# ScalarE takes the rounding of the gated products and the copy of V, and the batch loop is written out

### What is the reference?

```python
x = x + (relu(x @ Wd_b.T + bd) @ Wu_b.T + bu)          # Wd_b, Wu_b: per batch, from cond
xn = gamma_a * rmsnorm(x) + beta_a
q, k, v = split(xn @ W_q.T), split(xn @ W_k.T), split(xn @ W_v.T)
x = x + alpha_a * (softmax(scale * q @ k.T) @ v).merge() @ W_o.T
y = gamma_f * rmsnorm(x) + beta_f
x = x + alpha_f * ((silu(y @ gate_w.T) * (y @ hidden_w.T)) @ out_w.T + out_b)
```

### Which lines change?

ScalarE, in place of VectorE, rounds `act` to its high part (32 times), right after the product, and copies V for batches 1 to 3 (6 times; the first batch's copy stays on VectorE). On all five engines, the sync engine included, the loop over the batches becomes a Python loop, so every batch has its own instructions, with constants where registers stood.

```diff
@@ ScalarE @@
                 def s_hid(b, f):
+                    sc.wait_ge(act_ready, FC * b + f + 1)
+                    if f >= 2:
+                        sc.wait_ge(outc_done, (FC - 1) * b + f - 1)
+                    nc.scalar.copy(acts[:, 0, f % 2, :], act[:, f % 2, :]).then_inc(act_hi, 1)
                     if f == 1:
...
+                def s_vcopy(f, first, i):
+                    if first:
+                        return
+                    sc.wait_ge(v_ready, 2 * f + i + 1)
+                    nc.scalar.copy(vaug[:, 2 * i:2 * i + 2, :, 0:DH],
+                                   ps[:, 4 + i, :].rearrange("p (t h d) -> p t h d", t=2, h=NH)).then_inc(v_copied, 1)
@@ VectorE @@
                 def s_vcopy(f, first, i):
+                    if not first:
+                        return
                     dve.wait_ge(v_ready, 2 * f + i + 1)
...
                     nc.vector.tensor_tensor(act[:, f % 2, :], ps[:, 5, :], sg[:], ALU.mult).then_inc(act_ready, 1)
-                    dve.wait_ge(act_ready, FC * b + f + 1)
-                    nc.vector.tensor_copy(acts[:, 0, f % 2, :], act[:, f % 2, :]).then_inc(act_hi, 1)
@@ every engine (TensorE's loop shown) @@
-                with pe.Fori(0, B - 1) as b:
+                for b in range(B - 1):
                     body(b, True)
                 body(B - 1, False)
@@ operands indexed by the batch, one of several @@
-            return conds[:, kind, bass.ds(2 * b + c, 1)]
+            return conds[:, kind, 2 * b + c:2 * b + c + 1]
```

More of the change, by code:

```diff
@@ L346, in load_x @@
                 def load_x(f):
-                    sp.dma_start(xnat[:], x[bass.ds(f, 1)].rearrange("b (t p) d -> p (b t) d", p=P)).then_inc(x_loaded, 16)
+                    sp.dma_start(xnat[:], x[f:f + 1].rearrange("b (t p) d -> p (b t) d", p=P)).then_inc(x_loaded, 16)
                 def load_dw(f, m, loaded):
                     for e in range(2):
-                        src = dw_scr[m, bass.ds(2 * f + e, 1)].rearrange("o c r n -> r (o c) n")
+                        src = dw_scr[m, 2 * f + e:2 * f + e + 1].rearrange("o c r n -> r (o c) n")
                         dst = dwl[e:P:2, m * D:(m + 1) * D].rearrange("p (c n) -> p c n", c=2)
@@ L414, in body @@
                     sp.sem_inc(passed_s, 1)
-                    sp.dma_start(out[bass.ds(b, 1)].rearrange("b (t p) d -> p (b t) d", p=P), onat[:]).then_inc(out_stored, 16)
+                    sp.dma_start(out[b:b + 1].rearrange("b (t p) d -> p (b t) d", p=P), onat[:]).then_inc(out_stored, 16)
                     sp.wait_ge(out_stored, 16 * b + 16)
@@ L482, in _ @@
                     turns(0, entries(s))
-                with sp.Fori(0, B - 2) as b:
+                for b in range(B - 2):
                     body(b, True, True)
@@ L841, in s_hid @@
                         for c in range(DC):
-                            nc.scalar.activation(xb[:, c, :], xb[:, c, :], ACT.Identity, bias=aob[:, bass.ds(b, 1), c]).then_inc(bias_added, 1)
+                            nc.scalar.activation(xb[:, c, :], xb[:, c, :], ACT.Identity, bias=aob[:, b:b + 1, c]).then_inc(bias_added, 1)
                 def s_xcopy(f, first):
@@ L878, in step @@
                             at_half(2 * s + j // 2)
-                front = {"late": s_late, "xcopy": s_xcopy, "qksplit": s_qksplit, "relu": s_relu, "squares": lambda f, first: squares(xn, xr, x1_ready, f, x1_sq),
+                front = {"late": s_late, "xcopy": s_xcopy, "qksplit": s_qksplit, "relu": s_relu, "vcopy": s_vcopy,
+                         "squares": lambda f, first: squares(xn, xr, x1_ready, f, x1_sq),
                          "step": lambda f, first, s: step(f, s), "scores": lambda f, first, s: step(f, s)}
@@ L911, in _ @@
                 first_front(front)
-                with sc.Fori(0, B - 1) as b:
+                for b in range(B - 1):
                     body(b, True)
@@ L1092, in s_back_rows @@
                     for c in range(DC):
-                        nc.vector.scalar_tensor_tensor(yn[:, c, :], xb[:, c, :], gamma38[:, bass.ds(2 * b + c, 1)], ps[:, 7, :],
+                        nc.vector.scalar_tensor_tensor(yn[:, c, :], xb[:, c, :], gamma38[:, 2 * b + c:2 * b + c + 1], ps[:, 7, :],
                                                        ALU.mult, ALU.mult).then_inc(yn_scaled, 1)
@@ L1164, in _ @@
                 first_front(front)
-                with dve.Fori(0, B - 1) as b:
+                for b in range(B - 1):
                     body(b, True)
@@ L1255, in _ @@
                 first_front(front)
-                with pool.Fori(0, B - 1) as b:
+                for b in range(B - 1):
                     body(b, True)
```

### What does the profiler show before the change?

The page is one execution under the profiler, slowest core; times in us unless marked ns, Lnnn a source line. Parts: engine busy times, 40 slices in busy tenths (PEclk is TensorE's granted clock), DMA queues, the critical chain, the costliest instruction groups (busy, mean ns, idle before and its releaser), DMA issues.

```text
span 601.2 us, 7926 instructions
## 1 busy us (share of the span) xinstructions
PE 517.0 (86%) x2535; PEld 284.7 (47%) x2535; DVE 358.6 (60%) x632; ACT 246.3 (41%) x438; POOL 122.3 (20%) x112
## 2 busy tenths in 40 slices
PE   6898668489989879989898899898979998986896
PEld 4565446211334457743245577333356762213684
DVE  1454444387676667777765677786756777723322
ACT  2455525212565331155752312557613117682311
POOL 0311442330121012232300122324001220000131
PEclk9999758655899979999999699999997999998799
DMA  9998333950013840010149200100591001000001
GB/s 292 368 391 300 108 128 114 239 120 2 1 46 115 220 95 1 2 36 1 53 138 233 48 1 0 35 1 1 165 232 21 1 0 37 2 1 0 1 0 35
DMA packets 43445, 53.80 MB, mean 89 GB/s; under 512 B 5856, under 2 KB 40416, under 8 KB 41504
## 3 DMA queue, kind: packets, MB, share of 16 engines
q1 hardware_dynamic: 42768, 52.61, 29.3%
q0 software_dynamic: 576, 0.79, 0.6%
q10 hardware_dynamic: 80, 0.13, 0.1%
HBM read 37.62 MB, written 15.73 MB: 89 GB/s over the span
## 4 chain that ended last, share of the span: by engine, by line
PE 55%; issue 18%; DVE 11%; DMA 8%; POOL 3%; ACT 3%; SPq 1%; DVEq 0%; POOLq 0%; ACTq 0%
PE ps L723 11%; PE ps L646 9%; PE ps L673 7%; DVE negmax L1036 5%; PE ps L728 5%; PE ps L705 4%; PE ps L663 4%; PE ps L501 3%; DMA dd_in<-in_L_cond_Wdd 2%; PE ps L709 2%; DMA dw_scr<-dw_out 2%; PE ps L512 1%; DMA kst<-qk_scr 1%; DMA dd_in<-in_L_cond_Wdu 1%; ACT probs L828 1%
## 5 line engine op out<-in xcount | busy, mean ns | idle before, releaser
L1036 DVE TENSOR_REDUCE negmax<-ps 128x1 f32<-128x512 f32 x256 | 163.5, 684 | 63.3 <-PE ps L646 61.9
L828 ACT ACTIVATE probs<-ps 128x512 f32<-128x512 f32 x256 | 137.4, 600 | 108.4 <-PE ps L663 107.9
L646 PE MATMUL ps<-kst,qst 96*128 96x512 bf16 x256 | 99.7, 422 | 20.2 <-DVE negmax L1036 9.7
L663 PE MATMUL ps<-qst,kst 98*128 98x512 bf16 x256 | 89.2, 394 | 5.0 <-ACT probs L828 4.9
L673 PE MATMUL ps<-probs,vaug 128*32 128x512 f32 x512 | 69.9, 619 | 6.0 <-ACT probs L828 4.3
L1241 POOL TENSOR_TENSOR acts<-act,acts 128x512 fp32r<-128x512 f32 x32 | 41.1, 1284 | 131.3 <-DVE acts L1115 131.3
L834 ACT ACTIVATE sg<-ps 128x512 f32<-128x512 f32 x32 | 19.1, 597 | 114.4 <-PE ps L728 114.4
L646 PEld LDWEIGHTS ps<-kst,qst 96*128 96x128 bf16 x256 | 22.6, 102 | 77.8 <-DVE negmax L1036 50.6
L663 PEld LDWEIGHTS ps<-qst,kst 98*128 98x128 bf16 x256 | 22.1, 99 | 75.5 <-ACT probs L828 60.0
L723 PE MATMUL ps<-ys,gw 128*128 128x512 f32 x128 | 42.6, 458 | 6.0 <-ACT ys L820 6.0
L501 PE MATMUL ps<-ident,dd_in 128*128 128x128 f32 x256 | 35.8, 298 | 8.8 <-DMA dd_in<-in_L_cond_Wdd 6.7
(11 more groups left out here) (150 smaller groups left out, 648.1 us busy)
## 6 DMA issues: line engine op xcount, KB each, us to landing
dd_in<-in_L_cond_Wdu SPq DMA_DIRECT2D x8, 1024.0 KB, 8.3
dd_in<-in_L_cond_Wdd SPq DMA_DIRECT2D x7, 1024.0 KB, 7.6
qst<-qk_scr SPq DMA_DIRECT2D x8, 768.0 KB, 6.1
kst<-qk_scr SPq DMA_DIRECT2D x8, 768.0 KB, 9.0
qk_scr<-qs SPq DMA_DIRECT2D x8, 384.0 KB, 4.8
qk_scr<-ks SPq DMA_DIRECT2D x8, 384.0 KB, 5.3
xnat<-in_x SPq DMA_DIRECT2D x4, 512.0 KB, 6.7
qk_scr<-qs SPq DMA_DIRECT2D x8, 256.0 KB, 5.0
```

The lines of the kernel that those rows point to most:

```text
L646: pe.matmul(ps[:, bank, :], qst[0:KMAX, h, t * P:(t + 1) * P], kst[0:KMAX, h, :], start=True, stop=True).then_inc(max_ready, 1)
L663: pe.matmul(ps[:, 4 + t % 3, :], kst[0:KALL, 4 * g + j, kt * P:(kt + 1) * P], qst[0:KALL, 4 * g + j, :], start=True, stop=True).then_inc(s ...
L828: nc.scalar.activation(probs[:, s % NPR, j, :], ps[:, 4 + t % 3, :], ACT.Exp, scale=SCALE).then_inc(exp_done, 1)
L1036: nc.vector.tensor_reduce(negmax[:, h, t:t + 1], ps[:, bank, :], AX_X, ALU.max, negate=True).then_inc(max_read, 1)
```

### What were the times without the change?

| what | value |
|---|---|
| time, median of 3 (lowest to highest) | 597.99 us (597.53 to 598.88) |
| time of the profiled execution; its span | 603.03 us; 601.2 us |
| TensorE matmuls, busy | 517.0 us, 86% |
| VectorE busy | 358.6 us, 60% |
| ScalarE busy | 246.3 us, 41% |
| GpSimd busy | 122.3 us, 20% |
| rounding of `act` on VectorE (L1115) | 32 instructions, median 427 ns |
| copy of V on VectorE (L1026) | 8 instructions, median 687 ns |

### What happened to the run time?

New time over old: 0.9959, so close to no change.

| | before | after |
|---|---|---|
| time, median of 20 (lowest to highest) | 598.29 us (596.43 to 605.95) | 596.15 us (593.31 to 599.00) |
| ratio, 95% interval | | 0.9959 (0.9943 to 0.9976) |
| profiled execution; its span | 603.03 us; 601.2 us | 593.31 us; 591.2 us |
| VectorE busy; ScalarE busy | 358.6; 246.3 us | 342.1; 269.8 us |
| rounding of `act`, mean | 427 ns, VectorE | 620 ns, ScalarE |

The kernel is faster by 0.41%, between 0.24% and 0.57%; of 598.29 us that is 2.5 us, between 1.4 and 3.4 us. The ratio is that of the means of the fast runs, without the slow one of 605.95 us, and so not quite that of the medians. Much of that comes from ahead of the loop.

A forecast was written before the change was run, and what follows sets the result against it. TensorE was taken to set the time where the change acts. 597.99 us plus 0.24 after the last chunk minus 0.3 for register-indexed operands gave 597.9 us, range 595.6 to 599.6.

The forecast's parts named there:

- the likeliest case, no change: Whole kernel: time stays within 0.2% of before, forecast 597.9 us; chance 0.55.
- the loop seems to cost nothing: Batch loop: the attention step shows the same 0.26 us TensorE wait in looped batch 0 and straight batch 3.
- VectorE's normalisation: Looped batches: register-indexed operands may cost time there; gain 0 to 0.5 us each, 0.3 us likely for all three.
- rounding on ScalarE is off the path except after the last chunk: Feed-forward: TensorE hardly waits for VectorE, so moving roundings matters only after the last chunk; last batch ends 0.24 us later.
- the hand-over put at 0.05 us: After the last chunk: estimated extra time for passing work between engines, 0.05 us, part of the 0.24 us.
- The row maxima in the other three batches: Between last hidden chunk and its output product in three batches: they hide the longer rounding.
- V's copy saves nothing: After V's copy VectorE still waits 0.59 us for TensorE's output projection, so moving the copy off VectorE gains nothing.
- The slower rival: TensorE's issue: bringing in three times the loop's instructions leaves one 2 us gap per looped batch, 604 us; chance of slower 0.19.

### Why the likeliest case, no change, missed, and which steps held

The forecast was 597.9 us, no change. The measured 596.15 us still lies in the range given, 595.6 to 599.6 us, but it is the width of the range that holds it, and not the sum.

**The main cause.** The kernel became faster by 0.41% (0.24% to 0.57%) because its loops were written out, not because work moved. With the loops alone written out the ratio was 0.9941 (0.9920 to 0.9961); with the work alone moved it was 1.0019 (0.9990 to 1.0049). VectorE's and ScalarE's loops carry it: written out alone they gave 0.9942 (0.9918 to 0.9965), TensorE's alone 0.9989 (0.9967 to 1.0011). The part that the trace shows link by link is mostly operands addressed by a register. With all loops and waits kept and only these operands put at a fixed address (batch 0's, for every batch), the ratio was 0.9971 (0.9949 to 0.9993), and three instructions between attention and feed-forward started earlier: VectorE's residual by 0.12 us, VectorE's scaling by 0.11 us, ScalarE's bias by 0.10 us. TensorE stands idle there at the end of the chains that they are in. In the kernel before, the profile shows a register instruction of 0.05 to 0.065 us on the engine's sequencer ahead of each, in the looped batches only; with fixed operands it is gone. The five kernels in which VectorE reads these operands at a constant address have medians of 595.9 to 596.5 us, the three others of 598.0 to 600.3 us. The intervals of 0.9942 and 0.9971 overlap, so the ratios alone don't tell how much of the cost of VectorE's and ScalarE's loops the operands are.

**The step that failed: that the loop seems to cost nothing.** It was read from an attention step in which TensorE waited 0.26 us both inside the loop and in straight code. That step has no operand indexed by the batch, so it couldn't show the cost. For each looped batch a gain of 0 to 0.5 us was allowed, in VectorE's normalisation alone, and the sum took 0.3 us for all three together, with no row behind the choice. The runs showed 0.63 us in each: 0.34 us for the stretches with the three links above, 0.12 us for VectorE's last residual at the end of the feed-forward, 0.08 us for VectorE's waits against registers where the row maxima are turned, 0.09 us for TensorE's waits in the second half of attention; 1.9 us in all. The kernel before already held the evidence: from the start of the row sums' turn to the first gate product batch 1 took 2.99 us inside the loop (332.18 to 335.17) and batch 3, in straight code, 2.78 us:

```profile
556.28 1.11 PE L593 MATMUL ps<-ident,rst 128*128 128x128 f32 x4 [1.34 <-POOL rst L1231]
...
559.06 2.08 PE L723 MATMUL ps<-ys,gw 128*128 128x512 f32 x4 [1.66 <-ACT ys L820]
```

**Right but for its sizes: rounding on ScalarE is off the path except after the last chunk.** In the first batch's feed-forward VectorE's work fell from 31.82 to 28.23 us of 42, and a chunk still took 5.05 us, with TensorE busy for 40.6 us. After the last chunk 0.24 us were forecast, and the output product started 0.19 us later, both in the changed kernel and with the moves alone. The size was off by the hand-over put at 0.05 us, which no run shows: between the starts of product and rounding 0.72 us pass across engines and 0.73 us passed on VectorE alone, so only the conversion's 620 ns against 427 ns counts. The row maxima in the other three batches did not hide the moves quite: from the last chunk's first output product to the result's turn, batch 1 took 4.51 us with the moves alone and 4.46 us before.

**Right: V's copy saves nothing.** In the kernel with the moves alone VectorE was idle for 2.90 us ahead of the residual and started it as late as before, 0.56 us after the projection's last two products started.

**The slower rival did not come.** It asked for gaps in TensorE's issue, since three times the loop's instructions have to be brought in. The profile's two instruction queues moved 0.43 MB in place of 0.27 MB, so more was brought in. From the result's turn to the next batch's first transpose, across TensorE's branch back, 6.15 us pass with the loop (263.66 to 269.81 us) and without (256.11 to 262.26 us). The Trainium skill's page "Runtime: NRT & Kernel Launch", section "Instruction fetch mechanics", says that the sequencer streams straight code by itself and that a taken branch to code outside its window stalls. This trace agrees with the first (6.15 us either way) and shows no stall of TensorE at this branch.

**What stays open.** The links sum to 1.9 us. Less 0.2 us at the end and 0.1 us that the moves cost in the looped batches, that is 1.6 us, within the 1.4 to 3.4 us that the change measured; the loops alone gained 2.3 to 4.8 us, so at least 0.4 us of that has no link. In batch 2 the four profiled kernels with the shortest link before the feed-forward got TensorE's full clock back sooner and passed the feed-forward in 45.33 to 45.42 us, the other four in 45.95 to 46.68 us; the two batches before show no such split. But the kernel with VectorE's loop alone is one of the latter four, and from batch 1's first transpose to the end it still takes 446.8 us, as little as the kernels of the first group (446.5 to 447.1 us), where the other three take 449.1 us and more. Whether the shorter wait brings the clock back earlier, or this was chance, is not shown.

### What carries over to other kernels?

Look for operands addressed by a loop's register (a scale or a bias per batch) in the links where TensorE stands idle, and compare the same link in a looped and in a straight batch, not a stretch that has none. The profile's view of the line shows the register instruction ahead of it. Each such instruction cost 0.10 to 0.12 us here, and a fixed address or a written-out loop took it away. Moving 0.43 us instructions off an engine that TensorE doesn't wait for gained nothing, and at the one place where TensorE did wait the slower engine's 0.62 us in place of 0.43 us was paid.

### What did the runs show of the hardware that was not expected?

- An instruction on VectorE or ScalarE with an operand addressed by a register started 0.10 to 0.12 us later after the event that released it than the same instruction at a fixed address, with its waits unchanged. A register instruction of 0.05 to 0.065 us stood between the two; the instruction itself took as long as before (744 ns for VectorE's scaling in both).
- On VectorE two waits against registers ahead of one instruction added 0.08 us (0.39 against 0.31 us from start to start), with a register instruction of 0.04 us between.
- Handing `act` from VectorE to ScalarE took no longer than keeping it on VectorE (0.72 against 0.73 us from start to start).
- The setup, with the same code in all eight kernels, differed by 6.7 us between profiled executions (144.67 to 151.38 us to the first transpose of batch 1's x), more than the change gained (1.4 to 3.4 us).
